# Mixture-of-experts stages: down products eight groups behind the gate and up products, routing of units among the groups, one semaphore for each two groups of coefficient rows

## The diff under test

Down products follow their gate and up products by eight steps instead of one, with ten buffers `it` instead of three. VectorE multiplies with the coefficient rows seven steps after it made the product. Step 0 follows the normalisation of unit 0 alone; normalising on GpSimd now covers units 1 to 3. The units are turned at steps 2, 4 and 6, and routed in three batches (unit 0, unit 1, units 2 and 3) from steps 1, 6 and 11. A coefficient semaphore covers two groups. The ten warming matmuls of 128 columns become three of 512.

```diff
--- before.py
+++ after.py
@@ -1408,14 +1408,18 @@
     PGate, PUp, PX, PAcc, PM = bank[0:2], bank[2:4], bank[4], bank[5:7], bank[7]
     G, R = mo.groups, mo.routed
     ORDER = (R, *range(R))
-    BUFS, WARM = 3, 10
-    HALF = CHUNKS // 2
-    BATCHES = (slice(0, HALF), slice(HALF, CHUNKS))
+    N = UNITS * G
+    LAG, WARM = 8, 3
+    BUFS = LAG + 2
+    BATCHES = ((0,), (1,), (2, 3))
+    TURN_AT, LOGITS_AT = {1: 2, 2: 4, 3: 6}, (1, 6, 11)
+    chunks = lambda k: slice(BATCHES[k][0] * UC, (BATCHES[k][-1] + 1) * UC)
+    ORDER_M = [(kind, x) for k, units in enumerate(BATCHES) for kind, x in (("L", k), *(("C", u) for u in units))]
     s_var, s_rstd, s_xn, s_mod, s_lg, s_ex, s_oh, s_cT, s_mix, s_down, s_chain = (
         sem(n) for n in "var rstd xn mod lg ex oh cT mix down chain".split())
     xt_w, xt_r, pm_w, pm_r, acc_r = (sem(n) for n in "xt_w xt_r pm_w pm_r acc_r".split())
     gate_w, gate_r, up_w, up_r = (sem(n) for n in "gate_w gate_r up_w up_r".split())
-    s_cb = [[sem(f"cb{p}_{h}") for h in range(2)] for p in range(2)]
+    s_cb = [[sem(f"cb{p}_{h}") for h in range(R // 2)] for p in range(2)]
     s_add = sem("add")
     bna = sb(f"{tag}_bna", [P, CHUNKS, 2])
     var, rstd = sb(f"{tag}_var", [P, CHUNKS]), sb(f"{tag}_rstd", [P, CHUNKS])
@@ -1452,7 +1456,7 @@
                 for i in range(mo.per):
                     sp.dma_start(cb[u % 2][i * mo.f:(i + 1) * mo.f, j, :],
                                  rows[u, mo.per * j + i, :].partition_broadcast(mo.f)
-                                 ).then_inc(s_cb[u % 2][2 * j // R], 16)
+                                 ).then_inc(s_cb[u % 2][j // 2], 16)
 
         def store(u):
 
@@ -1471,11 +1475,11 @@
 
     @block.gpsimd
     def _(g):
-        for k, own in enumerate(BATCHES):
+        for k, own in enumerate((slice(0, UC), slice(UC, CHUNKS))):
             g.wait_ge(s_var, k + 1)
             nc.gpsimd.tensor_tensor(rstd[:, own], var[:, own], shared.mhalf[:, own], ALU.pow).then_inc(s_rstd, 1)
         g.wait_ge(s_rstd, 2)
-        for c in range(HALF, CHUNKS):
+        for c in range(UC, CHUNKS):
             ins = nc.gpsimd.tensor_scalar(xn[:, c, :], shared.x_tok[:, c, :], bna[:, c, 0:1], rstd[:, c:c + 1],
                                           ALU.subtract, ALU.mult)
             if c % UC == UC - 1:
@@ -1493,21 +1497,20 @@
                 ins = pe.transpose(PX[:, c * P:(c + 1) * P], xn[:, u * UC + c, :], shared.ident[:])
             ins.then_inc(xt_w, 1)
 
-        def logits(u):
-
-            pe.wait_ge(xt_r, u + 1)
-            if u % 2 == 0:
-                need(pe, pm_r, TURN_M["L", u // 2])
-            for c in range(UC):
-                k = u % 2 * UC + c
-                ins = pe.matmul(PM[:, k * EXPERTS:(k + 1) * EXPERTS], hT[:, u, c * P:(c + 1) * P],
-                                mo.router[:], start=True, stop=True)
-            if u % 2 == 1:
-                ins.then_inc(pm_w, 1)
+        def logits(k):
+
+            need(pe, pm_r, TURN_M["L", k])
+            for u in BATCHES[k]:
+                pe.wait_ge(xt_r, u + 1)
+                for c in range(UC):
+                    i = (u - BATCHES[k][0]) * UC + c
+                    ins = pe.matmul(PM[:, i * EXPERTS:(i + 1) * EXPERTS], hT[:, u, c * P:(c + 1) * P],
+                                    mo.router[:], start=True, stop=True)
+            ins.then_inc(pm_w, 1)
 
         def coefficients(u):
 
-            pe.wait_ge(s_oh, u // 2 + 1)
+            pe.wait_ge(s_oh, next(k for k, units in enumerate(BATCHES) if u in units) + 1)
             need(pe, pm_r, TURN_M["C", u])
             for c in range(UC):
                 ins = pe.transpose(PM[0:EXPERTS, c * P:(c + 1) * P], oh[0][:, u * UC + c, :], shared.ident[:])
@@ -1515,8 +1518,6 @@
 
         def gate_up(k):
 
-            if k >= UNITS * G:
-                return
             u, g, b = k // G, ORDER[k % G], k % 2
             pe.wait_ge(xt_r, u + 1)
             for bk, w, r, wt_ in ((PGate[b], gate_w, gate_r, mo.gate), (PUp[b], up_w, up_r, mo.up)):
@@ -1535,33 +1536,27 @@
             ins.then_inc(s_down, 1)
 
         for k in range(WARM):
-            pe.matmul(PAcc[k % 2][:, 0:P], shared.ident[:], shared.ident[:], start=True, stop=True)
+            pe.matmul(PAcc[k % 2][:], shared.ident[:], shared.x_tok[:, 0:UC, :], start=True, stop=True)
         turned(0)
-        turned(1)
-        logits(0)
-        logits(1)
-        gate_up(0)
-        gate_up(1)
-        for k in range(UNITS * G):
-            if k == 0:
-                coefficients(0)
-            elif k in (1, 2):
-                turned(k + 1)
-            if k >= 1:
-                down(k - 1)
-                gate_up(k + 1)
-            if k == 1:
-                coefficients(1)
-            elif k in (3, 4):
-                logits(k - 1)
-            elif k in (8, 9):
-                coefficients(k - 6)
+        for k in range(N + LAG):
+            if k < N:
+                gate_up(k)
+            if k >= LAG:
+                down(k - LAG)
+            for u in range(1, UNITS):
+                if k == TURN_AT[u]:
+                    turned(u)
+            for b, units in enumerate(BATCHES):
+                at = k - LOGITS_AT[b]
+                if at == 0:
+                    logits(b)
+                if 0 <= at - 4 < len(units):
+                    coefficients(units[at - 4])
             i = k - (UNITS - 1) * G
-            if i >= 0 and pr is not None:
+            if 0 <= i < G and pr is not None:
                 if i == 0:
                     pe.wait_ge(pm_r, len(TURN_M))
                 pr.start_tensor(pe, PM, i)
-        down(UNITS * G - 1)
 
     @block.scalar
     def _(act):
@@ -1596,18 +1591,17 @@
             nc.scalar.activation(sg[b][:], PGate[b][:], ACT.Silu).then_inc(gate_r, 1)
 
         shifted(0)
-        shifted(1)
-        exponentials(0)
-        for k in range(UNITS * G):
+        for k in range(N):
             silu(k)
-            if k < 2:
-                turned_coefficients(k)
-            if k in (1, 2):
-                shifted(k + 1)
-            elif k == 6:
-                exponentials(1)
-            elif k in (8, 9):
-                turned_coefficients(k - 6)
+            for u in range(1, UNITS):
+                if k == TURN_AT[u]:
+                    shifted(u)
+            for b, units in enumerate(BATCHES):
+                at = k - LOGITS_AT[b]
+                if at == 1:
+                    exponentials(b)
+                if 0 <= at - 4 < len(units):
+                    turned_coefficients(units[at - 4])
             i = k - (UNITS - 1) * G
             if i >= 0 and pr is not None:
                 pr.start_scalar(act, PM, i)
@@ -1673,18 +1667,23 @@
             link(ins)
             V.tensor_tensor(oh[0][:, own, :], oh[0][:, own, :], oh[1][:, own, :], ALU.add).then_inc(s_oh, 1)
 
-        def mix(k):
-
-            u, g, b, t = k // G, ORDER[k % G], k % 2, it[k % BUFS]
+        def product(k):
+
+            b, t = k % 2, it[k % BUFS]
             v.wait_ge(up_w, k + 1)
             v.wait_ge(gate_r, k + 1)
             need(v, s_down, k - BUFS + 1)
             V.tensor_tensor(t[:], sg[b][:], PUp[b][:], ALU.mult).then_inc(up_r, 1)
+
+        def mix(k):
+
+            u, g, t = k // G, ORDER[k % G], it[k % BUFS]
             v.wait_ge(up_r, k + 1)
             if g == R:
+                need(v, s_mix, k)
                 v.sem_inc(s_mix, 1)
             else:
-                v.wait_ge(s_cb[u % 2][2 * g // R], 16 * mo.per * R // 2 * (u // 2 + 1))
+                v.wait_ge(s_cb[u % 2][g // 2], 32 * mo.per * (u // 2 + 1))
                 V.tensor_tensor(t[:], t[:], cb[u % 2][:, g, :], ALU.mult).then_inc(s_mix, 1)
 
         def add(u):
@@ -1703,32 +1702,34 @@
                 for c in range(u * UC, (u + 1) * UC):
                     V.bn_stats(shared.bns[:, c, :], shared.x_tok[:, c, :])
 
-        stats(BATCHES[0])
+        stats(slice(0, UC))
         V.tensor_scalar(shift[:, 0, :], mo.mod[:, 4, :], 1.0, None, ALU.add)
         V.tensor_scalar(shift[:, 1, :], mo.mod[:, 3, :], 0.0, None, ALU.add).then_inc(s_mod, 1)
         v.wait_ge(s_rstd, 1)
-        for c in range(HALF):
+        for c in range(UC):
             ins = V.tensor_scalar(xn[:, c, :], shared.x_tok[:, c, :], bna[:, c, 0:1], rstd[:, c:c + 1],
                                   ALU.subtract, ALU.mult)
-            if c % UC == UC - 1:
-                ins.then_inc(s_xn, 1)
-        stats(BATCHES[1])
+        ins.then_inc(s_xn, 1)
+        stats(slice(UC, CHUNKS))
         v.wait_ge(shared.s_w2, 16 * shared.late)
-        route(0)
-        places(0)
-        weights(0)
-        for k in range(UNITS * G):
-            mix(k)
-            u, i = k // G, k % G
-            if i == 0 and u >= 1:
-                add(u - 1)
-            if k == 4:
-                route(1)
-            elif k == 5:
-                places(1)
-            elif k == 6:
-                weights(1)
```

(23 more changed lines are left out.)

## The computation

```python
shared_out = jax.nn.silu(x @ shared_gate_w) * (x @ shared_up_w) @ shared_down_w
router_probs = jax.nn.softmax(x_flat @ router_w, axis=-1)
topk_probs, topk_idx = jax.lax.top_k(router_probs, K)                 # K = 2 of 16 experts
coeff = jnp.einsum('tk,tke->te', topk_probs, jax.nn.one_hot(topk_idx, E, dtype=x.dtype))
for g, u, d, c in experts:                                            # the scan, written out
    acc = acc + (jax.nn.silu(x_flat @ g) * (x_flat @ u)) @ d * c[:, None]
out = acc + shared_out
```

## The kernel as it stood

| what | value |
|---|---|
| median of three runs | 876.62 us (875.63 to 880.42) |
| profiled execution: its own time, its span | 878.47 us, 876.7 us |
| TensorE busy | 719.4 us, 82% of the span |
| VectorE busy | 607.1 us, 69% |
| ScalarE busy | 482.8 us, 55% |
| GpSimd busy | 317.5 us, 36% |
| mean granted TensorE clock | 0.905 |
| gate and up products of both mixtures (L1524) | 112 instructions each, 56 steps |
| down products of both mixtures (L1533) | 448 instructions |

### One profiled run, no edit

One profiled execution on the slowest core, in us unless ns is written; L12 is line 12 of the kernel. 1 busy time (PEld: TensorE's weight loads), 2 busy tenths in 40 slices (PEclk: granted clock), 3 DMA queues, 4 the chain that ended last, 5 costly groups with the idle time before them and its releaser, 6 DMA issues. The chain is left out here.

```text
span 876.7 us, 15814 instructions
## 1 busy us (share of the span) xinstructions
PE 719.4 (82%) x5477; PEld 451.7 (52%) x5477; DVE 607.1 (69%) x1504; ACT 482.8 (55%) x953; POOL 317.5 (36%) x407
## 2 busy tenths in 40 slices
PE   3277699898988988999745599997889898878887
PEld 3245355555555555555425356654455555545555
DVE  1666888899998989889984355665566666634455
ACT  2166788888888888887631222221455665543321
POOL 2527565555665555555553600024303020004000
PEclk8589999999999999999985799998799999997899
DMA  5301020000010000000000233300000000000222
GB/s 134 147 2 27 7 47 17 6 2 3 17 30 8 2 3 3 2 1 2 3 1 0 90 107 100 96 1 1 0 3 1 1 2 1 1 2 21 79 64 85
DMA packets 33337, 24.56 MB, mean 28 GB/s; under 512 B 17469, under 2 KB 25178, under 8 KB 33258
## 3 DMA queue, kind: packets, MB, share of 16 engines
q1 hardware_dynamic: 30746, 22.75, 9.1%
q10 hardware_dynamic: 2512, 0.79, 0.4%
HBM read 19.73 MB, written 1.31 MB: 24 GB/s over the span
## 5 line engine op out<-in xcount | busy, mean ns | idle before, releaser
L601 PE MATMUL bank<-hnT,wi_all 128*128 128x512 f32 x192 | 119.5, 709 | 20.4 <-DVE cv L1186 9.0
L2128 DVE TENSOR_REDUCE mx<-bank 128x2 f32<-128x512 f32 x128 | 83.8, 687 | 56.7 <-PE bank L1988 56.7
L1186 DVE SCALAR_TENSOR_TENSOR cv<-bank,par,cv 128x510 f32<-128x510 f32 x144 | 107.1, 744 | 15.5 <-ACT cv L908 11.9
L1216 DVE SCALAR_TENSOR_TENSOR eb<-eb,Gs 128x512 f32<-128x512 f32 x128 | 99.1, 796 | 7.3 <-POOL Gs L420 4.5
L2081 ACT ACTIVATE Pt<-bank 128x512 f32<-128x512 f32 x128 | 69.5, 595 | 52.6 <-PE bank L2002 52.5
L1988 PE MATMUL bank<-km,q 32*128 32x256 f32 x512 | 77.6, 420 | 21.0 <-ACT Pt L2081 14.0
L1596 ACT ACTIVATE f_sg<-bank 128x512 f32<-128x512 f32 x56 | 33.5, 598 | 103.1 <-PE bank L1524 99.8
L993 ACT ACTIVATE eb<-bank 128x512 f32<-128x512 f32 x128 | 74.6, 598 | 18.3 <-PE bank L722 17.0
L1533 PEld LDWEIGHTS bank<-moe_down,f_it 128*128 128x128 f32 x448 | 58.9, 198 | 40.5 <-DVE f_it L1688 24.6
L1682 DVE TENSOR_TENSOR f_it<-f_sg,bank 128x512 f32<-128x512 f32 x56 | 38.4, 685 | 59.3 <-PE bank L1524 47.8
L453 POOL TENSOR_TENSOR cv<-cv,prod 128x255 f32<-128x255 f32 (+2 forms) x96 | 73.9, 789 | 8.1 <-ACT cv L908 5.5
(11 more groups left out here) (238 smaller groups left out, 1467.0 us busy)
## 6 DMA issues: line engine op xcount, KB each, us to landing
f_cb<-f_rows SPq DMA_DIRECT2D x64, 128.0 KB, 3.0
f_cb<-f_rows SPq DMA_DIRECT2D x64, 64.0 KB, 2.1
cdiag<-negsel SPq DMA_DIRECT2D x8, 256.0 KB, 2.5
cdiag<-cTs SPq DMA_DIRECT2D x128, 3.0 KB
wi_all<-in_W_in SPq DMA_DIRECT2D x1, 1164.0 KB, 9.9
x_tok<-in_x SPq DMA_DIRECT2D x4, 256.0 KB, 14.6
out_x<-x_tok SPq DMA_DIRECT2D x4, 256.0 KB, 2.4
wo_all<-in_W_out SPq DMA_DIRECT2D x1, 512.0 KB, 7.9
```

Of the source, the lines that this page charges most:

```text
L601: pe.matmul(bk[:], wi_all[:, layer(m), off:off + P], hnT[m % 2][:], start=True, stop=True).then_inc(w, 1)
L1186: ins = V.scalar_tensor_tensor(acc[:, :, s:], src[:, :, :SEQ - s], par[:, layer(m), j:j + 1], acc[:, :, s:], ALU.mult, ALU.add)
L1216: V.scalar_tensor_tensor(e[:], e[:], 1.0, Gs[n % 2][:, i // 2, None, :].to_broadcast([P, 4, CHUNK]), ALU.min, ALU.mult).then_inc(s_M, 1)
L2128: V.tensor_reduce(mx[s][:, :, col], PN[H % NB][:].rearrange("p (c t) -> p c t", c=2), AX.X, ALU.max).then_inc(n_r[H % NB], 1)
```

## On the chip

Faster: a run takes 1.3% less time than it did.

| what | before | after |
|---|---|---|
| median | 876.18 us (875.63 to 880.42) | 865.39 us (863.71 to 866.81) |
| ratio, 95% interval | | 0.9871 (0.9838 to 0.9904) |
| profiled execution: its own time, its span | 878.47 us, 876.7 us | 865.36 us, 863.6 us |
| TensorE busy | 719.4 us, 82% | 710.0 us, 82% |
| mean granted TensorE clock | 0.905 | 0.909 |

The account below looks back on a forecast made before the run. TensorE was taken to bound the kernel once coefficients flow, so only mixture starts and ends could shrink: 11 us (first mixture) + 10.5 (second) + 1 (ends) = 22.5 us, giving 854 us, between 845 and 865.

Parts of the forecast that it names:

- The work bounds the mixtures and stays: Mixtures once coefficients flow: TensorE busy 10.00 of 10 us, 2.5 us a step; only the start of each can shrink.
- First mixture, 11 us: Start of the first mixture: earlier start and seven more steps of gate and up done ahead save 9 to 13 us.
- the rows' delay of 2 us: First mixture: coefficient rows expected near 503 instead of 500.85, about 2 us taken off the 11.9 us for steps ahead.
- Second mixture, 10.5 us: Second mixture: routing again starts earlier, saving 10.5 us; five-step units leave less slack, a later unit may wait 1 to 2 us.
- The ends, 0.5 us each: End of each mixture: silu, product and coefficient product behind the last gate saved, eight down products follow; about 0.5 us each.
- Routing between the steps: First mixture: routing now sits between the products on VectorE; 1 us taken off for stalls while it shares that engine.
- The way to the other side: Second mixture: VectorE blocks on late rows before the next unit's routing, three units 9 us each, 881 us; slower had chance 0.04.

## Looking back

### Why the prediction was right about the direction and had the gain twice too large

The main cause of the measured gain is that TensorE now does gate and up products while the first coefficient rows travel through DRAM. With the lag of eight steps as the only change the kernel took 862.7 us, 13.5 us less than before; with the whole change but a lag of five it took 893.1 us, 16.9 us more. The whole change took 865.4 us, 10.8 us less. In a second profile of the kernel before TensorE waited 5.10 us for the first rows of the first mixture, in the changed kernel 0.41 us.

The forecast was 854 us, in a range of 845 to 865: faster was right, the gain of 22.6 us was twice the measured one, and the time lies 0.4 us above the range. Against the second profile of the kernel before, whose time is that of the median, the change took 7.7 us from the first mixture and 6.4 us from the second and gave back 3.1 us outside them; with the ends the sum had 11.5 us, 11 us and nothing.

- The work bounds the mixtures and stays, 2.5 us a step; only the starts can shrink. Right: steps in the middle take 2.6 us after the change too (gate products at 823.74, 826.35 and 828.96), and what went is idle time of TensorE, 3.10 us busy of 10 before, 9.13 of 10 after in the window that answers to it.
- First mixture, 11 us: 2.4 us for starting earlier and 11.9 us for seven more steps of gate and up done ahead, less 2 us for rows that come later and 1 us for stalls. Against the profile that the forecast was read from, the mixture lost 10.4 us, the first gate product came 2.4 us sooner after the mixture's first matmul (9.7 to 7.3 us), the rows 2.3 us later, and the wait was 0.41 us instead of the 2 to 3 expected. That the sum comes so close is in part luck, as it counts the earlier start twice: it is by starting earlier that ten steps are done when the rows come. Seven steps less 2.3 us are 9.6 us, and the rest came from the half clock behind the long gap, where the first step of the kernel before took 4.9 us instead of 2.6, a term that the sum gave no figure of its own. The step that failed is the rows' delay of 2 us, as it took one execution for the kernel. In the second profile of the kernel before the rows came 25.1 us into the mixture and not 27.8: 1.3 us of the difference is the clock of the first products, 1.3 us the time from the write of the coefficients to the first transfer behind it (2.20 us instead of 3.50). Against that profile the change delays the rows by 4.9 us, and the mixture gains 7.7 us. Neither the clock at a mixture's start nor that write can be read from one profile.
- Second mixture, 10.5 us, with a wait of 1 to 2 us for a later unit. This is the term that was mis-sized most. The mixture lost 6.4 to 6.7 us. Its two last units are routed only from step 11; SyncE then issues 16 transfers for the one (8.4 us) and a store, while the other's coefficients, transposed at 836.72, wait until 845.49, and then its 16, and after all gate and up products TensorE waits 3.5 us for the rows of the last unit's first pair of groups. With the transfers of those two units left out, and the rows of the first two units used in their place, the mixture was 5.3 us shorter and the kernel took 859.2 us. With the routing two steps sooner and nothing left out it took 862.2 us, an interval that just overlaps that of the changed kernel, but in its trace the wait of 3.5 us is gone and the last transfers and the end both come 2 us sooner. The forecast knew that slack was short in a mixture of five steps a unit and did not count the chain from routing to the last transfer.
- The ends, 0.5 us each. Missed in the second mixture for the reason above. In the first, a wait of 1.73 us for VectorE stands among the last eight down products. No run measures the ends by themselves.
- Routing between the steps: "less 1 us for stalls", and otherwise free. It isn't a gain either: the lag alone, with the routing of before, made the first mixture 2.0 us longer and the second 1.6 us shorter than the whole change, and the kernel no slower.
- The way to the other side was that VectorE, working in order, blocks on rows ahead of the next unit's routing, so that the rows of three units are late by 9 us each, 881 us. It did not happen at a lag of eight. With a lag of five TensorE did wait 6.60, 6.47 and 6.55 us in the second mixture, each time followed by products at half clock, and the mixture was 22.6 us longer, so the price per unit was about right. But the blocking alone doesn't explain it: in the first mixture of that run the wait for rows held VectorE for 8.36 us ahead of the next unit's routing too, and no later unit waited. What differs is how many steps lie between the one that transposes a unit's coefficients and the one that first needs its rows: in the second mixture none for three of the four units at a lag of five, three at a lag of eight, and in the first mixture four or more from the second unit on. The last point is read from the program and those two mixtures, and no run tests it by itself.
- Outside the mixtures nothing was forecast. The attention took 1.0 us longer: in the four kernels in which its first score products took 2.08 us (half clock) it lasted 182.4 to 182.7 us, and in the four in which they took 1.13 to 1.50 us, 181.3 to 181.7 us. The Mamba layers, the same code, ended at 473.1 to 476.6 us over eight profiles. The four kernels whose mixtures warm TensorE with three matmuls of 512 columns are the four latest of these; why is open, and so is whether these 3.1 us belong to the change or to single executions.

One more cost of the spread routing shows in the trace of the changed kernel, ScalarE around the first exponentials (L1577) between two silus (L1591):

```profile
491.20 1.28 ACT L1577 ACT_TABLE_LOAD   x1
492.49 0.26 ACT L1577 ACTIVATE f_ex<-f_ex 128x68 f32<-128x68 f32 x1
492.77 1.28 ACT L1591 ACT_TABLE_LOAD   x1
494.06 1.08 ACT L1591 ACTIVATE f_sg<-bank 128x512 f32<-128x512 f32 x2
```

Each of the three batches of routing puts two table loads of 1.28 us between silus, and a mixture has seven loads where it had three. Here VectorE's next product stood 3.24 us idle and TensorE 0.87 us. The Trainium skill, "ScalarE: Activation LUTs", section "What ACT_TABLE_LOAD costs", gives 1283 ns for the load, which this trace shows, and a drain of 1380 ns beside it, which it doesn't show: the exponential starts 1.29 us after the load does, and the load 0.02 us after the activation before it ends. What these loads cost the kernel was not measured by itself.

### What to carry to other kernels

Where an operand comes by a detour (here 7 to 12 us through DRAM), let the engine that bounds the kernel run ahead by as many steps as the detour lasts. Count those steps for every unit, from the step that asks for the operand to the step that needs it, and try that change by itself: here the lag alone was worth at least as much as the whole change. When a consumer is moved back, follow the last unit's operand from its source to its last transfer: with no other work left behind it, its lateness is paid in full. A step of the critical engine that runs at half clock in one profile may run at the full one in the next, so take such a term from two profiles or leave it out. When an engine is made to work ahead, compare what is done when the operand arrives, and don't add the earlier start to it once more.

### What the runs showed of the hardware

- The clock behind a gap: each wait of 6.5 to 7.0 us of TensorE was followed by products at half speed (2.08 us instead of 1.05 for a down step), for 4 to 10 us; in the 7.9 us behind one of them the granted clock was 0.50. A single wait of 1.83 us cost no clock, but in the kernel that routes the second mixture sooner waits of 1.41, 0.83 and 0.68 us with a few products between them were followed by products at half speed (1.91 us instead of 1.02 for an up product). The full clock at the first mixture's first gate product came with either warming, and in the kernel before in one profile and not in the other (1.10 and 2.06 us). In the second mixture that kernel had half the clock there in both profiles, while with the same warming and the lag alone it had the full one.
- A transfer of 64 KB took 2.0 us from issue to landing, one of 128 KB 3.0 us, but SyncE issued the 16 of a unit over 7.3 to 10.3 us, so the order of issue, not the size of one transfer, set when the last rows came. The first of these transfers waits until the write of the coefficients has landed, and was issued 2.20 us after it in one profile of the kernel before and 3.50 us in the other. The Trainium skill, "DMA: Bandwidth & Descriptors", section "Anatomy of one DMA — SWDGE (gpsimd) path", has a fixed cost of about 2.0 us for one transfer, measured for another engine's queue; the smaller transfers here, at 2.0 us, agree with it, and the larger took 1.0 us more.
